# Routed experts: GpSimd's two drains between the experts taken out

**Trace summary.** The page is one execution under the profiler, slowest core; times in us unless marked ns, Lnnn a source line. Parts: engine busy times, 40 slices in busy tenths (PEclk is TensorE's granted clock), DMA queues, the critical chain, the costliest instruction groups (busy, mean ns, idle before and its releaser), DMA issues.

```text
span 474.9 us, 7916 instructions
## 1 busy us (share of the span) xinstructions
PE 458.2 (96%) x2493; PEld 393.2 (83%) x2493; DVE 316.9 (67%) x789; ACT 268.1 (56%) x417; POOL 212.5 (45%) x175
## 2 busy tenths in 40 slices
PE   2999999999999999999999999999999999999993
PEld 1478888888888888888889999999999999999982
DVE  6679888878876554479469776566666676666520
ACT  4766556666564643633345676566655577656431
POOL 0513444664543475426168354443435455443242
PEclk9999999999999999999999999999999999999998
DMA  8643874776664542254289999889879998888555
GB/s 297 196 171 126 267 262 165 235 257 205 241 209 151 179 155 95 55 68 63 35 230 172 284 307 270 252 272 287 268 197 262 247 274 273 266 245 223 110 63 72
DMA packets 29166, 95.04 MB, mean 200 GB/s; under 512 B 4816, under 2 KB 5328, under 8 KB 28624
## 3 DMA queue, kind: packets, MB, share of 16 engines
q0 software_dynamic: 17040, 43.66, 37.4%
q1 hardware_dynamic: 11808, 50.98, 32.1%
q10 hardware_dynamic: 288, 0.01, 0.0%
HBM read 67.50 MB, written 28.70 MB: 203 GB/s over the span
## 4 chain that ended last, share of the span: by engine, by line
PE 95%; ACT 1%; DVE 1%; DMA 1%; POOLq 0%; POOL 0%; issue 0%
PE psG L1314 51%; PE psY L1314 32%; PE psT L1319 8%; PE psG L1572 1%; PE psG L1343 1%; DMA tok_i<-in_ids 1%; PE psY L1331 1%; ACT arena L563 0%; POOLq L81 0%; ACT arena L554 0%; PE psY L1450 0%; PE psG L1344 0%; POOL out L513 0%; PE psY L1476 0%; PE psG L1319 0%
## 5 line engine op out<-in xcount | busy, mean ns | idle before, releaser
L1314 PE MATMUL psY<-arena 128*128 (+1 forms) x372 | 90.8, 394 | 0.0
L1314 PEld LDWEIGHTS psY<-arena 128*128 128x128 f32 x372 | 68.7, 188 | 14.1 <-issue 0.2
L504 POOL DMA_INDIRECT ht<-out,idx x32 | 33.7, 1052 | 59.0 <-PE psT L1319 43.2
L1314 PE MATMUL psY<-slot,arena 128*128 128x512 f32 x240 | 58.8, 394 | 0.0
L1089 DVE TENSOR_TENSOR slot<-raw,slot 128x1536 fp32r<-128x1536 f32 x25 | 43.9, 1757 | 19.5 <-ACT slot L635 19.5
L1314 PE MATMUL psG<-arena 128*128 x228 | 56.8, 398 | 0.0
L1089 DVE TENSOR_TENSOR arena<-raw,arena 128x1536 fp32r<-128x1536 f32 x24 | 42.0, 1758 | 16.4 <-ACT arena L635 16.3
L1314 PEld LDWEIGHTS psY<-slot,arena 128*128 128x128 f32 x240 | 44.2, 188 | 9.2 <-ACT xh_sb L679 0.3
L1314 PE MATMUL psG<-arena,slot 128*128 128x512 f32 x216 | 51.3, 392 | 0.0
L1314 PEld LDWEIGHTS psG<-arena 128*128 128x128 f32 x228 | 41.5, 188 | 8.3 <-issue 0.4
L750 ACT ACTIVATE s_sb<-psG 128x224 f32<-128x224 f32 (+1 forms) x48 | 17.6, 366 | 54.6 <-PE psG L1314 54.6
(11 more groups left out here) (231 smaller groups left out, 814.6 us busy)
## 6 DMA issues: line engine op xcount, KB each, us to landing
raw<-in_w SPq DMA_DIRECT2D x51, 768.0 KB, 5.9
padded<-xh_sb SPq DMA_DIRECT2D x19, 256.0 KB, 2.3
raw<-in_ctx_t SPq DMA_DIRECT2D x2, 1024.0 KB, 8.7
ht<-in_ctx_t SPq DMA_DIRECT2D x1, 1024.0 KB, 11.7
xh_sb<-in_ctx_t SPq DMA_DIRECT2D x1, 1024.0 KB, 7.1
out<-log_sb SPq DMA_DIRECT2D x4, 256.0 KB, 7.6
ht<-out,idx POOLq DMA_INDIRECT x32, 5.2
xb<-in_x,idx POOLq DMA_INDIRECT x19, 3.8
```

What stands on the lines that cost most here:

```text
L504: pool.indirect_dma_start(ht[:, n, :], None, halves_of_out, slots(e * NA + a, 0)).then_inc(g_here[n], 16)
L1314: ins = pe.matmul(ps, left[a], right[b], start=n == 0 and m == 0, stop=n == total - 1 and m == 2)
```

**Old kernel.**

| what | before |
|---|---|
| median of 3 runs | 477.3 us |
| profiled execution, own time | 476.73 us |
| its span | 474.9 us |
| TensorE busy | 458.2 us (96%) |
| VectorE busy | 316.9 us (67%) |
| ScalarE busy | 268.1 us (56%) |
| GpSimd busy | 212.5 us (45%) |
| TensorE's share of the chain that ended last | 95% |
| mean granted clock of TensorE | 0.996 |

**Computes.**

```python
x = x + tanh(g_xattn[0]) * _L0_xattn_ref(_layernorm(x), itok, ctx, ctx, ctx)      # 4 experts by token id
x = x + tanh(g_ffn[0]) * _L0_ffn_ref(_layernorm(x), ...)

def _L0_ffn_ref(x, input_ids, gate_w, gate_b, W1, W3, W2, Ws1, Ws3, Ws2):
    ...
    _, idx = top_k(sqrt(softplus(xt @ gate_w.T)) + gate_b, 2)
    ...
    buf = zeros((16, 256, 512)).at[e, posc].add(x_pairs)          # tokens of each expert
    h = silu(einsum('ecd,eid->eci', buf, W1)) * einsum('ecd,eid->eci', buf, W3)
    out = einsum('eci,edi->ecd', h, W2)
    y = (out[e, posc] * weights).reshape(T, 2, 512).sum(axis=1)
    shared = (silu(xt @ Ws1.T) * (xt @ Ws3.T)) @ Ws2.T
    return y + shared
```

**Patch.** GpSimd's drain after expert 4 and its drain after expert 12 are taken out; nothing else changes.

```diff
@@ -513,7 +513,6 @@
-            DRAINED = (4, 12)
             pool.wait_ge(r2_idx, 1)
             gather(0)
             gather(1)
@@ -531,9 +530,6 @@
                 add(e)
                 if e + 5 < E2:
                     gather(e + 5)
-                if e in DRAINED:
-
-                    pool.drain()
```

**Outcome.** Run time went up by 0.91%.

| what | before | after |
|---|---|---|
| median | 477.08 us (475.91 to 478.29, 6 runs) | 481.62 us (480.7 to 482.3, 6 runs) |
| span of the profiled execution | 474.9 us | 479.9 us |
| GpSimd's drain at the end of the kernel | 6.21 us | 10.43 us |

The ratio is 1.0091 (95% interval 1.0077 to 1.0105): 4.5 us slower. First the chain of waits of the kernel after, where it answers to the earlier trace rows, and at its end.

What follows compares the result with a forecast made beforehand. The prediction took TensorE to bound the stage of the routed experts. Its terms, 0 us from the first drain and 0 us from the second on 477.3 us, gave a forecast of 477.2 us, range 476.3 to 478.4 us.

Steps and rivals of the forecast that it cites:

- TensorE sets the pace of the experts: Stage of the routed experts: TensorE's matmuls run without a gap from 300 to 466 us, 13.18 us per expert.
- the first drain held an add back by 6.5 us: After expert 4: result ready at 344.62 us, add started at 351.37 us; no matmul delayed, so nothing comes back.
- the second drain was over before the next result: After expert 12: a drain of about 8 us inside 8.76 us of GpSimd idle time; nothing on the end moves.
- The sum is 0 us from the first and 0 us from the second: Both drains' places between the experts: removing them changes the 477.3 us kernel by 0 us each.
- the 0 us of the second drain: After expert 12: taking this drain out was claimed to gain or cost 0 us.
- The way to the other side: Last adds: without the drains, queue upkeep falls there as an 8.0 us wait, about 485 us; slower by over 0.3%: 0.08.
- the 135 transfers ahead of the first drain: Before expert 4's drain: 135 indirect transfers show no 8.0 us upkeep wait, taken as speaking against the slower case.

**Why the prediction was wrong: the work of a drain is put off, not saved.**

The main cause: in every trace here GpSimd ends the execution with a drain that the source does not write, and a drain takes longer the more indirect transfers have been issued since the last one, up to somewhere over 100 of them. With the drains after experts 4 and 12 only 6 transfers were left for the closing one, which took 6.2 us and ended 0.2 us after the last adds had landed. Without them 169 were left; it took 10.4 us and ended 4.4 us after the landing, with no engine busy and no transfer under way. That is 4.2 us of the 4.5 us by which the medians differ; the rest is within the scatter of the start of the experts' stage, 1.0 us between the traces here.

- That TensorE sets the pace of the experts, and that the drains cost it nothing: right. From the same matmul early in the stage to ScalarE's row near the end both kernels take 190.65 us.
- That the first drain held an add back by 6.5 us and that nothing of this comes back: right. The add goes out 6.5 us earlier now, and no matmul moved.
- That the second drain was over before the next result, so that nothing moves there: right for the place. GpSimd's idle time there is 8.76 us before and after.
- "The sum is 0 us from the first and 0 us from the second": this is the step that failed. It counted what each drain costs where it stands and left out what it does for a later one. With the drain after expert 12 put back alone, the kernel took 477.25 us, as before the change (ratio 1.0002, 0.9991 to 1.0013): this one drain carries the whole effect, and the first is needless beside it. So the term that failed is the 0 us of the second drain, which is worth 4.2 us at the end once the first is gone too. With the drain after expert 4 alone, which leaves 34 transfers to the closing drain, the kernel was 1.4 us slower than with both. With one drain ahead of the first expert's add, 54 are left and it was 2.0 us slower.
- The way to the other side that the prediction named, upkeep which falls unasked on the end for 8.0 us, was the mechanism, with a price twice too high. It was given little weight (0.08 for slower by over 0.3%) because the 135 transfers ahead of the first drain show no wait. That was no evidence: upkeep can go unpaid until a drain, and the end of a kernel is one. The row to look for was in the trace of before, under the line of the function as a whole: a closing drain of 6.2 us. The chain of waits ended at 470.74 us of 474.9, and the prediction left out what filled the rest.

That transfers and not the time since the last drain make the work was shown by adding some. With one drain after expert 4, 27 more indirect gathers of 128 short rows behind it moved the end of the closing drain from 1.4 to 2.5 us after the landing. In the kernel without drains, 42 more of 16 rows made the closing drain 1.2 us longer (10.43 to 11.64 us) and the kernel 482.5 us. That it is not traffic was shown by the kernel with the second drain alone, whose adds go out just as early.

Not settled is the exact law. Up to 115 transfers each is worth about 0.042 us (a drain ends 1.4 us after the landing with 34, 2.2 us with 54, 4.7 us with 115), but 135 to 169 of them take 4.2 to 5.1 us, and 42 more of 128 rows on top of 169 add nothing. That would fit a bounded list that GpSimd clears as it goes once it is full. But a list of so many transfers would not have grown by the 42 of 16 rows either, so its bound would have to be in rows or the like, while the clearing is paid by the transfer. No run looked at such a list, and this stays a guess. The Trainium skill, page "DMA: Bandwidth & Descriptors", section "SWDGE vs HWDGE vs iDMA", states that GpSimd itself writes a descriptor pair for each operation to rings in a set-aside part of SBUF. No run here shows the rings or their length.

**What to carry to other kernels.**

A drain that looks useless inside a kernel may be doing work that the end of the kernel must do otherwise, where nothing hides it; here, with 169 indirect transfers of GpSimd, one drain in an idle gap of GpSimd with 6 transfers left to come took away 4.2 of the 4.5 us of loss, and an earlier one beside it brought nothing more. Ask what lies between the last row of the chain of waits and the end of the span, by the view of the line that the kernel's end is put down to. Before writing zero for an instruction taken out, ask who will do its work.

**What the runs showed of the hardware that was not expected.**

- A drain of GpSimd is not a fixed cost: it took 7.24 us with 28 transfers since the last and 11.0 us at the same place with 163. Its length alone misleads, as it also holds the landing of the last transfer: the drain ahead of the first add took 12.2 us with 115 transfers behind it, and the one after expert 4 took 9.3 us with 135. Their last transfers landed 6.7 and 3.9 us after the start of their issue, and from the landing on the two drains took 4.7 and 4.2 us.
- An indirect transfer's row on GpSimd is only the issuing: the last add's row is 1.54 us long, and it landed 5.2 us after its start. This agrees with the Trainium skill, page "Perfetto Trace Analysis", section "DMA Instruction — SWDGE (GPSIMD)", which says that the reported end is that of generating the descriptors and not that of the data movement.
- GpSimd could fall behind by much here before it mattered: the first add of an expert started 8.5 us late with a drain put ahead of it (288.62 against 280.08 us), and the stage of the experts took 190.65 us as ever.
